# Named activation table sets, and a new order of pads, weight loads and list loads between two stages of a routed feed-forward kernel

## What was changed

ScalarE's part for the shared expert's gate names the table set that it needs, and afterwards names the set that has both the logarithm and the exponential. Between the stages, the pads wait for a semaphore on the counts alone; on ScalarE they stand ahead of the late step, on SyncE behind the first two ring loads, which no longer wait for the table. The spare pad is written at the start. The first five list loads stand ahead of the third ring load, and the later ring loads, 3 to 6, are issued one in every second tile of the loop; slot 7 is loaded by `next_expert`.

```diff
+LOADED = 2 * (RING - 4)
...
+        s_counted = sem("counts_ready")
...
+            sp.wait_ge(s_const, 16 * CONSTS)
+            sp.dma_start(lists[E * REGION:E * REGION + P, :], pad).then_inc(s_pad_spare, 16)
...
             sp.wait_ge(s_wout[1], 16 * (E // 2))
-            sp.wait_ge(s_const, 16 * CONSTS)
-            sp.dma_start(lists[E * REGION:E * REGION + P, :], pad).then_inc(s_pad_spare, 16)
-            sp.wait_ge(s_rows, 1)
-            for e in range(0, E, 2):
-                pad_list(sp, e, s_pad[0])
-
             for e in range(2):
                 wait(sp, s_w, 16 * e)
                 sp.dma_start(ring[:, e].bitcast(F32), split_w[e]).then_inc(s_w, 16)
+            sp.wait_ge(s_counted, 1)
+            for e in range(0, E, 2):
+                pad_list(sp, e, s_pad[0])
             stages(sp, (-1, store_group), groups=late_groups)
-            sp.wait_ge(s_w, 16 * 2)
-            sp.dma_start(ring[:, 2].bitcast(F32), split_w[2]).then_inc(s_w, 16)
+            sp.wait_ge(s_rows, 1)
...
             for m in range(AHEAD):
                 load_tile(m, m)
-            for e in range(3, RING):
-                sp.wait_ge(s_w, 16 * e)
-                sp.dma_start(ring[:, e].bitcast(F32), split_w[e]).then_inc(s_w, 16)
+            sp.wait_ge(s_w, 16 * 2)
+            sp.dma_start(ring[:, 2].bitcast(F32), split_w[2]).then_inc(s_w, 16)
 
             def step_b(j, u, r):
                 if listed(j, AHEAD):
                     load_tile(j + AHEAD, (u + AHEAD) % 8)
-                if listed(j, -4) and not (isinstance(j, int) and j == 4):
-                    next_expert(j - 4)
+                if isinstance(j, int) and j % 2 == 0 and j < LOADED:
+                    e = 3 + j // 2
+                    sp.wait_ge(s_w, 16 * e)
+                    sp.dma_start(ring[:, e].bitcast(F32), split_w[e]).then_inc(s_w, 16)
+                if listed(j, -LOADED):
+                    next_expert(j - LOADED)
 
             each_tile(sp, step_b)
+            for m in range(SLOTS + DRAIN - LOADED, SLOTS):
+                next_expert(m)
...
             def shared_silu(s, p, r):
+                nc.scalar.preload_act_table_set("silu_and_others")
                 for f in range(KF):
...
                     nc.scalar.activation(sgate[:, f], p_s[f][:], ACT.Silu).then_inc(s_ssg[f], 1)
+                nc.scalar.preload_act_table_set("natural_log_exp_and_others")
...
-            stages(act, (-1, shared_silu), (-1, high0), (-1, high1), groups=late_groups)
-
-            act.wait_ge(s_rows, 1)
+            act.wait_ge(s_counted, 1)
             for e in range(1, E, 2):
                 pad_list(act, e, s_pad[1])
+            stages(act, (-1, shared_silu), (-1, high0), (-1, high1), groups=late_groups)
...
-            nc.vector.tensor_copy(counts_i[:], cnt[0:1, :])
+            nc.vector.tensor_copy(counts_i[:], cnt[0:1, :]).then_inc(s_counted, 1)
```

## The program it belongs to

```python
x = x + gnn(layernorm(x), adj, W, a)            # exp of leaky scores, softmax over neighbours
xn = layernorm(x)
shared = swiglu(xn @ shared_gate_up.T) @ shared_down.T       # silu(gate) * up
aff = sigmoid(xn @ gate_w.T)
sel = top_k(aff + expert_bias, 3)
gating = aff[sel] / (aff[sel].sum() + 1e-9)
routed = sum over the 3 of gating * (swiglu(xn @ expert_gate_up[e].T) @ expert_down[e].T)
x = x + shared + routed
```

## Where the time went without the edit

| what | value |
|---|---|
| median of 3 runs | 1100.44 us (1096.47 to 1104.64) |
| profiled execution | 1102.28 us, span 1100.4 us |
| TensorE busy | 888.6 us (81%) |
| ScalarE busy | 621.2 us (56%) |
| VectorE busy | 611.6 us (56%) |
| GpSimd busy | 546.2 us (50%) |
| ring load, issue to landing | 16 of 1536 KB, median 6.6 us |
| list tile load, issue to landing | 208 of 136.5 KB, median 2.1 us |

### One profiled run, no edit

The page is one execution under the profiler, slowest core; times in us unless marked ns, Lnnn a source line. Parts: engine busy times, 40 slices in busy tenths (PEclk is TensorE's granted clock), DMA queues, the critical chain, the costliest instruction groups (busy, mean ns, idle before and its releaser), DMA issues.

```text
span 1100.4 us, 25695 instructions
## 1 busy us (share of the span) xinstructions
PE 888.6 (81%) x5423; PEld 783.4 (71%) x5424; DVE 611.6 (56%) x2002; ACT 621.2 (56%) x1475; POOL 546.2 (50%) x445
## 2 busy tenths in 40 slices
PE   2667788877787786631299999999999999899994
PEld 2566677766676675531288888888888888688884
DVE  3367777775777667520145555555555555355552
ACT  3468888887788876300145555555555554355552
POOL 2204444554355446450055666566666664463774
PEclk9878888888788888875699999999999999899998
DMA  7834444544354433358756666677666668865863
GB/s 252 292 143 176 176 174 165 190 176 172 140 187 171 166 144 111 115 161 273 249 103 106 106 105 107 107 163 162 106 108 106 107 104 202 247 114 138 124 108 44
DMA packets 90816, 167.78 MB, mean 152 GB/s; under 512 B 11921, under 2 KB 76049, under 8 KB 86673
## 3 DMA queue, kind: packets, MB, share of 16 engines
q0 software_dynamic: 41728, 63.04, 30.3%
q1 hardware_dynamic: 47888, 103.10, 28.7%
q10 hardware_dynamic: 1152, 1.12, 0.4%
HBM read 76.66 MB, written 90.55 MB: 152 GB/s over the span
## 4 chain that ended last, share of the span: by engine, by line
PE 49%; DMA 19%; ACT 12%; issue 8%; DVE 8%; SPq 2%; POOLq 1%; POOL 0%; ACTq 0%; DVEq 0%
PE bank L1189 13%; PE bank L1191 13%; PE bank L1190 13%; DMA out<-ysb,dest 8%; DMA ring<-split_w 6%; DMA X<-in_x 4%; PE bank L1243 3%; PE bank L1273 3%; ACT ring L630 2%; DVE shl L968 2%; ACT ring L622 2%; ACT ring L592 1%; ACT L597 1%; ACT L610 1%; DMA xl<-lists 1%
## 5 line engine op out<-in xcount | busy, mean ns | idle before, releaser
L562 POOL DMA_INDIRECT out<-ysb,dest x208 | 324.7, 1561 | 282.1 <-ACT ysb L727 145.5
L528 POOL DMA_INDIRECT lists<-ring,pos x192 | 185.6, 967 | 216.6 <-DVE pos L949 157.6
L1060 DVE TENSOR_TENSOR xTl<-bank,xTh 128x256 fp32r<-128x256 f32 x208 | 88.4, 425 | 226.9 <-ACT xTh L711 209.1
L716 ACT ACTIVATE hTh<-bank 128x256 fp32r<-128x256 f32 x208 | 80.1, 385 | 203.2 <-PE bank L1273 201.4
L1189 PE MATMUL bank<-ring,xTh 128*128 x416 | 184.7, 444 | 2.3 <-issue 1.5
L1190 PE MATMUL bank<-ring,xTh 128*128 x416 | 165.6, 398 | 0.0
L1191 PE MATMUL bank<-ring,xTl 128*128 x416 | 165.6, 398 | 0.0
L711 ACT ACTIVATE xTh<-bank 128x256 fp32r<-128x256 f32 x208 | 80.2, 385 | 127.6 <-PE bank L1243 127.2
L1189 PE MATMUL bank<-ring,hTh 128*128 x416 | 134.7, 324 | 0.3 <-DVE hTl L1066 0.3
L1243 PE MATMUL bank<-cs,xl 128*128 128x128 f32 x416 | 80.4, 276 | 62.5 <-DMA xl<-lists 62.5
L1066 DVE TENSOR_TENSOR hTl<-bank,hTh 128x256 fp32r<-128x256 f32 x208 | 88.4, 425 | 76.2 <-ACT hTh L716 75.7
(11 more groups left out here) (153 smaller groups left out, 1921.5 us busy)
## 6 DMA issues: line engine op xcount, KB each, us to landing
xl<-lists SPq DMA_DIRECT2D x208, 136.5 KB, 2.1
split_w<-ring SPq DMA_DIRECT2D x16, 1536.0 KB, 5.0
ring<-split_w SPq DMA_DIRECT2D x16, 1536.0 KB, 6.6
ring<-in_weights SPq DMA_DIRECT2D x17, 768.0 KB, 5.5
X<-in_x POOLq DMA_DIRECT2D x16, 512.0 KB, 4.7
out<-X SPq DMA_DIRECT2D x16, 512.0 KB, 3.4
out<-ysb,dest POOLq DMA_INDIRECT x208, 3.9
lists<-ring,pos POOLq DMA_INDIRECT x192, 2.7
```

The lines of the kernel that those rows point to most:

```text
L528: nc.gpsimd.indirect_dma_start(out=lists, out_offset=bass.IndirectOffsetOnAxis(ap=pos[p][:, i:i + 1], axis=0), in_=x2[p][:, j, :], in_offs ...
L562: nc.gpsimd.indirect_dma_start(out=rows, out_offset=bass.IndirectOffsetOnAxis(ap=dest[u][:, 0:1], axis=0), in_=ysb[u][:], in_offset=None, ...
L716: nc.scalar.activation(hTh[:, u % 2].rearrange("p k t -> p (k t)"), p_hT[u % 2][:, 0:FF], ACT.Copy).then_inc(s_hh, 1)
L1060: nc.vector.tensor_tensor(xTl[:, u % 2].rearrange("p k t -> p (k t)"), p_xT[u % 2][:, 0:D], xTh[:, u % 2].rearrange("p k t -> p (k t)").bi ...
```

## On the chip

Run time went down by 8.7%.

| | before | after |
|---|---|---|
| median of 4 runs | 1101.68 us | 1005.94 us |
| span of the profiled execution | 1100.4 us | 1005.3 us |
| ScalarE busy | 621.2 us | 559.2 us |
| table loads of ScalarE | 82 | 34 |
| mean granted clock of TensorE | 0.902 | 0.952 |

The ratio is 0.9132, with a 95% interval of 0.9091 to 0.9173: 95.7 us less.

The account below looks back on a forecast made before the run. The prediction took the group steps' loop of ScalarE, VectorE and TensorE and the gap before the steady tile loop to bind: 1100 - 34 - 36 = 1030 us, stated as 1033 since something usually comes back, range 1016 to 1052.

Parts of the forecast that it names:

- guess2's two loads: Group steps: two table loads ahead of the high halves, 2.57 us, giving about 2.4 us a step, 34 us altogether.
- Guess1's two loads: Group steps: two table loads behind the high halves, said to fall where ScalarE waits anyway.
- The count of 14 steps: Group steps: about 14 were counted as gaining, since the first steps follow the input load; 34 us.
- The stretch between the stages: Gap between last group and steady tile loop: earlier list loads and fewer stalls would together give 36 us.
- ScalarE's pads would delay the last group by 8 us: Between the stages: 9.84 us of pads ahead of the last group's Silu bring table and last group 8 us later.
- the list loads would start 21 us earlier: Between the stages: with pads and both ring loads during the last group, list loads start about 21 us earlier.
- The stalls forecast at 5 us: First tiles: two list loads per ring load turn the sixth tile's 20.29 us wait into perhaps 5, gaining 15.

## Looking back

### Why the prediction was right in its direction and too small

**The main cause.** In the first stage ScalarE works out a starting value for each of two layer norms with a logarithm and an exponential, and each of these loaded a table in the steps from 84.58 us on, 25 loads at each of the two lines, 1.283 us a load: the first norm's pair of loads is called guess1 here, the second norm's guess2. Naming one table set that holds both functions shortened a group step of the first stage from 26.9 to 21.0 us. Done alone, it took the kernel from 1101.06 to 1034.81 us, 66 of the 96 us gained. Nearly all of the shorter step hangs on guess2's pair: with that pair alone put back into the changed kernel a step took 26.8 us.

| kernel | twelve steps, first to thirteenth load ahead of Silu | a step |
|---|---|---|
| before | 323.0 us | 26.9 us |
| before, TensorE's clock held by added matmuls | 301.8 us | 25.1 us |
| the same, with GpSimd's add moved | 291.2 us | 24.3 us |
| before, with the table sets alone | 252.3 us | 21.0 us |
| after | 252.4 us | 21.0 us |
| after, with guess1's pair put back | 254.9 us | 21.2 us |
| after, with guess2's pair put back | 321.4 us | 26.8 us |

**The step that failed** was the size of that term. The forecast took the loads at their own time: guess2's two loads, 2.57 us, of which VectorE would give 2.4, in 14 steps, 34 us. It left every other duration on the loop as the trace before had it. Those durations were themselves made by the loads. The kernel with guess2's two loads put back took 1079.44 us, 73.5 us more than the changed kernel's 1005.94, and 5.8 us a step, over twice their own time.

- *The clock.* ScalarE's loads made TensorE stand for 3.35 us ahead of the product with the attention weights in nearly every step, and then for up to 2.4 us (2.33 us in the step at 231 us of the trace before) ahead of the shared expert's down product. Behind that its granted clock was 0.50 to 0.55 in the first 3.5 us of the down product, in all twelve steps, with matmuls started 0.21 us apart in the step at 231 us, and 0.77 to 0.88 on average over a step's length (84 to 403 us). Without the loads it stood for 0.74 and 0.69 us; the granted clock was 1.00 in the same 3.5 us and 0.95 to 1.00 on average in the steps up to 350 us, with starts 0.12 us apart. In the same stretch, 190 to 217 us, it was 0.87 before and 1.00 after. With all loads kept and harmless matmuls put into the two waits, the clock was 0.92 to 1.00 in the steps (84 to 403 us) and the kernel took 1081.28 us instead of 1101.14: 20 us are the clock's.
- *GpSimd's add.* Between the two parts of the low half that TensorE waits for, a small VectorE instruction stood until GpSimd's add of 128x512 ended: in the step at 231 us a product of four elements, for 1.84 us, in seven others a product of 64 elements, for 1.38 to 1.62 us instead of 0.22. In the shorter step the low halves come before the add, and the four-element product takes 0.15 us. Moved on top of the held clock, the add brought the kernel from 1081.28 to 1074.13 us, 7 us, and a step from 25.1 to 24.3 us.
- *The loads themselves.* From 1074.13 to 1034.81 us, the kernel with the sets alone, 39 us are left, and as much in the twelve steps (291.2 to 252.3 us). By their own length guess2's loads are 12 x 2.57 = 31 us of it; no run measured them by themselves. The other 8 us are about what the added matmuls hid of the add's share: in all twelve steps of that run the down product started 1.00 us after the second low half was done, where it is 0.15 us in the kernels before and after, and 12 x 0.85 is 10 us. By this estimate the 70.7 us gained in twelve steps are some 21 of the clock, some 21 of the add and some 29 of the loads; the last is the 2.4 us a step that the forecast gave them.

**What was right in the steps.** Guess1's two loads were called off the path. Put back alone they cost 8 us (1014.05 against 1005.94), and 0.2 us a step, where 12 steps at 2.57 us would have been 31. That also refutes the tempting sum of four loads at 1.283 us a step, 5.13, which comes near the measured 5.9 by accident. The count of 14 steps was two too many: the 70.7 us gained lie in twelve.

**The stretch between the stages**, with the new order of pads, weight loads and list loads, was put at 36 us, and gave 29 (1034.81 to 1005.94). That ScalarE's pads would delay the last group by 8 us was right: its Silu started 22.8 us after the load ahead of the fifteenth Silu before, and 31.7 us after. That the list loads would start 21 us earlier was too much: this term was mis-sized. Counted from the same load they came 15.7 us earlier, since the last pad, issued at 414.18 us, took 12.4 us to land, beside scatters and ring loads, and SyncE waited for that and not for the table, ready at 424.4 us. The first tile was multiplied 2.4 us behind the start of the list loads, where it had been 5.8 us. The stalls forecast at 5 us, in place of one of 20.29 us, came to 5.7 us (all of TensorE's list waits up to 470 us but the first). Behind them TensorE waited 10.3 us for lists, where it had waited 5.3 us before; no run looked for the reason. Added up, 15.7 + 3.4 + 14.6 - 5.0 is 28.7 us, close to the 29 measured.

### What to carry to other kernels

A loop through several engines need not shorten by just the time of what is removed: ask which waits the removed work made, and whether a clock, or a meeting of two engines in one place, hangs on those waits. Two signs in the profile before told of it: the granted clock below 0.9 in a stage whose TensorE stands idle twice a step, and a four-element instruction of 1.84 us, where the same one took 0.15 us in other steps. Where a step's time is close to a simple sum, put one summand back alone before believing the sum.

### What the runs showed of the hardware

Several small VectorE instructions beside a GpSimd addition of 128x512 ended only with it: 1.84 to 1.86 us for a product of four elements, 1.38 to 1.62 us for one of 64, and 1.71 us for a cast of twelve elements, where the same instructions took 0.15 us in the kernel after, and at the median 0.22 us before and 0.17 us after. Not every one does: in the kernel after, index searches ran at their median of 0.17 us inside such an addition (from 244.06 us, 1.21 us long), and in the kernel before an addition on VectorE of 128x512 with one input from PSUM ran at its median of 0.69 us, from 421.71 us, inside one of GpSimd's (from 421.54 us, 1.20 us long). Adding useless matmuls to TensorE's waits made the otherwise unchanged kernel 1.8% faster (1081.28 against 1101.14 us); twice as many made it 0.5% slower (1107.19 against 1101.06 us).
